# Cross-attention and a mixture of experts on one core: the rounded half of h in slots 0 to 11 made by ScalarE alone

## The diff under test

The list of slots in which ScalarE makes `h_hi` grows by 1, 3, 5, 7, 9 and 11 (`EXP` is 12). From slot 12 on the lists are as they were, and slot 12 itself stays with VectorE. The two lists steer four places: ScalarE's second Gelu pass, VectorE's cast, the semaphore that readers of `h_hi` wait for, and TensorE's wait before it writes `p_u` again.

```diff
-    ACT_HI = [slot for slot in range(0, U, 2) if slot != EXP]
+    ACT_HI = [slot for slot in range(U) if slot < EXP or (slot % 2 == 0 and slot != EXP)]
     DVE_HI = [slot for slot in range(U) if slot not in ACT_HI]
     POOL_LOW = [slot for slot in range(U) if (slot % 2 and slot < POWERS[0] and slot != 19) or slot in (0, 2, 4, 6, 10)]
```

## The computation

```python
x = x + xattn(layernorm(x), ctx, ctx, Wq, Wk, Wv)      # relu projections, softmax over 64 keys per head
xn = layernorm(x)
topk_weights, topk_indices = top_k(softmax(xn @ router_w), 4)
topk_weights = topk_weights / sum(topk_weights)
h = gelu(einsum('bsd,edh->bseh', xn, up_w))            # tanh approximation
expert_outputs = einsum('bseh,ehd->bsed', h, down_w)
out = x + sum(topk_weights * gathered(expert_outputs))
```

## Where the time went without the edit

| | before |
|---|---|
| time, median of 3 (lowest to highest) | 1233.53 us (1233.4 to 1236.88) |
| the profiled execution, its own time | 1236.63 us |
| its span in the profile | 1234.9 us |
| TensorE matmuls (PE) busy | 1116.6 us, 90% |
| VectorE (DVE) busy | 969.8 us, 79% |
| ScalarE (ACT) busy | 691.0 us, 56% |
| GpSimd (POOL) busy | 695.5 us, 56% |
| mean granted TensorE clock | 0.982 of full speed |

### Profiler output for the unedited kernel

One profiled execution on the slowest core, in us unless ns is written; L12 is line 12 of the kernel. 1 busy time (PEld: TensorE's weight loads), 2 busy tenths in 40 slices (PEclk: granted clock), 3 DMA queues, 4 the chain that ended last, 5 costly groups with the idle time before them and its releaser, 6 DMA issues.

```text
span 1234.9 us, 21323 instructions
## 1 busy us (share of the span) xinstructions
PE 1116.6 (90%) x5987; PEld 916.6 (74%) x5987; DVE 969.8 (79%) x1945; ACT 691.0 (56%) x1109; POOL 695.5 (56%) x550
## 2 busy tenths in 40 slices
PE   2366999999899989999999998999989999999997
PEld 2355878778687877878778787877778787787875
DVE  6546787887878788787788878798887979878776
ACT  3123656565565656556565654666556565656564
POOL 4015484655648465574756546475654747566684
PEclk9978999999999999999899998999999999999999
DMA  8463533515053351706336170442506244240000
GB/s 200 54 60 35 62 34 50 54 24 81 3 68 37 51 55 20 81 4 70 37 42 62 17 87 3 59 45 39 67 9 72 26 58 46 37 50 10 1 10 9
DMA packets 132955, 56.42 MB, mean 46 GB/s; under 512 B 86224, under 2 KB 131664, under 8 KB 132816
## 3 DMA queue, kind: packets, MB, share of 16 engines
q1 hardware_dynamic: 132432, 54.23, 36.2%
q0 software_dynamic: 384, 0.53, 0.4%
HBM read 12.78 MB, written 4.19 MB: 14 GB/s over the span
## 4 chain that ended last, share of the span: by engine, by line
issue 32%; POOL 26%; PE 25%; DVE 8%; SPq 5%; DMA 1%; ACT 1%; POOLq 1%; DVEq 0%; ACTq 0%
POOL h_lo L489 10%; POOL acc L479 8%; POOL expert_p L469 6%; PE p_m L951 5%; SPq L327 4%; PE p_s L933 3%; PE p_u L843 2%; PE p_u L845 2%; PE p_u L844 2%; PE p_y L843 2%; PE p_y L845 2%; PE p_y L844 2%; POOL rstd L445 2%; DVE xn L639 2%; PE p_s L917 1%
## 5 line engine op out<-in xcount | busy, mean ns | idle before, releaser
L489 POOL TENSOR_TENSOR h_lo<-h_full,h_hi 128x512 fp32r<-128x512 f32 x256 | 342.6, 1344 | 333.2 <-DVE h_hi L817 314.2
L567 ACT ACTIVATE h_full<-p_u 128x512 f32<-128x512 f32 x512 | 306.9, 599 | 354.3 <-PE p_u L845 343.6
L820 DVE TENSOR_TENSOR h_lo<-h_full,h_hi 128x512 fp32r<-128x512 f32 x256 | 243.3, 956 | 46.5 <-ACT h_hi L572 41.8
L843 PE MATMUL p_u<-x_hi,up_hi 128*128 128x512 f32 x512 | 218.5, 427 | 9.4 <-issue 9.4
L843 PE MATMUL p_y<-h_hi,dn_hi 128*128 128x512 f32 x512 | 206.5, 403 | 10.2 <-DVE h_lo L820 9.2
L845 PE MATMUL p_u<-x_hi,up_lo 128*128 128x512 f32 x512 | 203.3, 397 | 0.0
L844 PE MATMUL p_u<-x_lo,up_hi 128*128 128x512 f32 x512 | 202.7, 396 | 0.0
L845 PE MATMUL p_y<-h_hi,dn_lo 128*128 128x512 f32 x512 | 202.4, 395 | 0.0
L844 PE MATMUL p_y<-h_lo,dn_hi 128*128 128x512 f32 x512 | 201.6, 394 | 0.0
L817 DVE CAST h_hi<-h_full 128x512 fp32r<-128x512 f32 x272 | 129.8, 482 | 26.9 <-ACT h_full L567 24.8
L572 ACT ACTIVATE h_hi<-p_u 128x512 fp32r<-128x512 f32 x240 | 142.5, 594 | 0.0
(11 more groups left out here) (131 smaller groups left out, 1620.3 us busy)
## 6 DMA issues: line engine op xcount, KB each, us to landing
k_rows<-k_hi SPq DMA_DIRECT2D x128, 64.0 KB
k_rows<-k_lo SPq DMA_DIRECT2D x128, 64.0 KB
q_rows<-q_hi SPq DMA_DIRECT2D x124, 64.0 KB
q_rows<-q_lo SPq DMA_DIRECT2D x124, 64.0 KB
c_in<-in_ctx_dram SPq DMA_DIRECT2D x16, 256.0 KB, 8.8
x_in<-in_x_dram SPq DMA_DIRECT2D x16, 256.0 KB, 9.2
v_rows<-v_sb SPq DMA_DIRECT2D x64, 64.0 KB, 5.1
out_dram<-c_in SPq DMA_DIRECT2D x16, 256.0 KB, 7.8
```

The source lines that it names most:

```text
L489: nc.gpsimd.tensor_tensor(h_lo[:, slot % NH, :], h_full[:, slot % NH, :], f32(h_hi[:, slot % NH, :]), ALU.subtract).then_inc(h_lo_pool, 1)
L567: nc.scalar.activation(h_full[:, slot % NH, :], p_u[:, slot % 2, :], ACT.Gelu_apprx_tanh).then_inc(h_full_ready, 1)
L820: nc.vector.tensor_tensor(h_lo[:, slot % NH, :], h_full[:, slot % NH, :], f32(h_hi[:, slot % NH, :]), ALU.subtract).then_inc(h_lo_dve, 1)
L843: nc.tensor.matmul(out, lhs_hi, rhs_hi, start=start, stop=False)
```

## Forecast, written ahead of the run

TensorE was taken to bound the kernel, busy 1116.6 of 1234.9 us. From 1233.5 us, 8 us (0.6 per group, 14 groups) came off, giving 1225.5; 1.5 went back for waits elsewhere: 1227 us, range 1219 to 1236.

## On the chip

The kernel needs nearly the same time, 0.45% more.

The changed kernel is slower by 0.45%: 1241.21 us (median of 22 runs, 1234.68 to 1247.81) against 1235.99 us for the kernel before (median of 22, 1227.24 to 1243.27); ratio 1.0045, 95% interval 1.0024 to 1.0067. The forecast was 1227 us and faster, with 1236 us as the upper bound. A ratio here is the recorded one, and it can differ by up to 0.15% from the quotient of the two medians beside it; the 1233.53 us further up is the median of three of the 22 runs.

A forecast was written before the change was run, and what follows sets the result against it.

The forecast's parts named there:

- TensorE sets the time, and the sums of moved work don't: Whole kernel: 46 us of casts leave VectorE, 57 us of passes join ScalarE (about 748 us busy); neither sum changes the time.
- GpSimd gets its input earlier, but TensorE hardly ever waits for GpSimd, so this earns nothing: Odd slots: GpSimd gets input up to 3 us earlier without waiting for VectorE's queue; claimed gain nothing.
- Most of the wait for xn stays, 0.25 us of it go: TensorE's wait for xn: without the cast of slot 5, xn would start about 0.25 us earlier; most of the wait stays.
- The cast of slot 7 gives 0.34 us back at the next scores: VectorE's queue ahead of the next xT_lo and probs: without this cast, the wait that follows falls by about 0.34 us.
- 0.6 us per group, 8 us in all: Gain from removing the casts of slots 5 and 7: 0.6 us per group, 8 us over 14 groups with all stages.
- The way to a slower kernel: TensorE overwriting p_u in odd slots waits for ScalarE's second pass; a quarter exposed costs 14 us, giving 1248; held unlikely.

## Afterwards

### Why the prediction was wrong

**The main cause of the outcome.** The change is slower because GpSimd's h_lo of slot 1 moved in time, onto a cast and a copy of 32 elements with which VectorE prepares the router's weights. Those went from 0.18 to 1.2 us each in the ten groups in which TensorE then waited for the weights, about 2.0 us each time and 20.5 us in all (0.8 before). That is more than the 13.7 us that the change took off TensorE's wait for xn (35.0 to 21.3 over the whole span). With GpSimd held back in slot 1 until the weights are done, and nothing else altered in the change, the kernel took 1214.2 us, where the change took 1244.4 and the kernel before 1240.1 on the same chip; with slot 1 alone moved to ScalarE it took 1260.3.

**TensorE sets the time, and the sums of moved work don't.** Right. The row of second passes grew by 57 us, as forecast, and no row of TensorE's waits names a second pass. ScalarE's busy time was 732 us and not 748, since passes overlap at their ends; nothing hung on that.

**GpSimd gets its input earlier, but TensorE hardly ever waits for GpSimd, so this earns nothing.** This step failed. The loss comes from it, and so does the gain at xn that was larger than forecast. It asked only who waits for GpSimd through a semaphore. GpSimd acts on VectorE without one: in this kernel a cast and a copy of 32 elements lasted until the GpSimd instruction beside them ended (1.20 and 1.21 us, 0.18 before), and so did the addition of 4 elements that ends the variance (1.19 us with all slots but 1 moved, 1.35 with slot 3 alone moved, 0.17 where GpSimd is idle). A sum over 32 elements and a reciprocal of 4 did not: they took 0.19 and 0.18 us in the middle of GpSimd's h_lo. The Trainium skill, "SBUF — State Buffer", section "SBUF: two separate sides", says that GpSimd and a VectorE instruction in a 2-port performance mode, or one with two SBUF inputs beside a GpSimd instruction that reads SBUF, share one pair of ports as an exclusive lock: whichever starts first has it for its whole instruction, and the other fully blocks. For the cast and the copy the trace agrees: each starts behind the start of a GpSimd instruction and ends within 0.07 us of the end of an h_lo. Two things stay open: no trace shows that they ran in a 2-port mode, and with slot 3 alone moved the addition's record starts 0.03 us ahead of GpSimd's, and it was still the addition that took 1.35 us.

**Most of the wait for xn stays, 0.25 us of it go.** The sum's term was too small. (xn is the normed input of the next group, which waits for the variance on VectorE and a power on GpSimd.) Between 200 and 1160 us that wait fell from 18.3 to 6.1 us, or 1.0 us per group. The forecast read the order from group 7 (counted from 0), which follows a turn of the loop. There its 0.25 us came: the time of slot 7 fell from 2.78 to 2.53 us with the cast of slot 5 alone moved. In that group GpSimd had just finished when the variance came (0.08 us between the two). In most others GpSimd was still on h_lo of slots 3 and 4, late behind the cast of slot 3. In group 13 the variance ended at 1050.83 before the change and GpSimd began the power only at 1052.00. GpSimd before:

```profile
1050.75 1.31 POOL L489 TENSOR_TENSOR h_lo<-h_full,h_hi 128x512 fp32r<-128x512 f32 x1
1052.00 1.22 POOL L445 TENSOR_TENSOR rstd<-var_eps,minus_half 128x4 f32<-128x4 f32 x1
```

and after, where the variance ended at 1049.57:

```profile
1048.26 1.29 POOL L489 TENSOR_TENSOR h_lo<-h_full,h_hi 128x512 fp32r<-128x512 f32 x1
1049.65 1.02 POOL L445 TENSOR_TENSOR rstd<-var_eps,minus_half 128x4 f32<-128x4 f32 x1
```

The wait of 1.17 us for GpSimd's queue became 0.08. With slot 3 alone moved, the time from slot 7's first up matmul to slot 8's fell by 1.04 us in such a group (3.82 to 2.78); with slot 5 alone, the cast that the forecast blamed, by 0.19. Neither kernel was clear of the time before (both ratio 0.9988): with slot 3 alone, slot 6 lost 0.85 us to a variance that now ran beside an h_lo.

**The cast of slot 7 gives 0.34 us back at the next scores.** The size was right: slot 9 fell from 2.85 to 2.53 us in the group measured, and in nearly all others. It stayed at 2.85 or 2.86 with slot 1, 3 or 5 alone moved; slot 7 was not moved alone, so that its cast is the cause is argued and not shown. Slot 14 fell by 0.2 us, which was not forecast.

**0.6 us per group, 8 us in all.** Too small for the gain and blind to the loss. Without the collision at slot 2 (GpSimd held back) the group fell by 1.8 us (70.97 to 69.19) and the kernel by 26 us.

**The way to a slower kernel.** The forecast's was TensorE kept by the second passes from writing `p_u` again, 14 us if a quarter of them were exposed. It did not come: no such wait stands in the trace after. The kernel got slower by a way that was not on the list.

### What to carry to other kernels

When work leaves VectorE for ScalarE, look at when GpSimd will start its next instruction, and which small cast, copy or scalar addition of VectorE will then run beside it. An idle time of GpSimd beside a short chain of VectorE on the critical path may be what keeps that chain short. If such an overlap costs time, one semaphore wait on GpSimd can be cheaper than any move of work: here a wait of 0.66 us in a group gave 2.0 us back. Read the order of engines in every kind of group that the loop has: the one that the forecast was read from, behind a turn of the loop, had neither the late power nor the exposed collision.

### What the runs showed of the hardware

- A VectorE cast or copy of 32 elements per partition, or an addition of a constant to 4, took 0.17 to 0.19 us beside an idle GpSimd, and up to 1.35 us beside a GpSimd subtraction of 512, with its end within 0.07 us of GpSimd's. What was left of the GpSimd instruction, not the work of VectorE, set the price.
- A VectorE sum over 32 elements and a reciprocal of 4, all in SBUF, took 0.19 and 0.18 us whether GpSimd was at such a subtraction or idle.
- Waits of TensorE of 2.0 us were at times followed by a spell at the lower clock (0.60 of full speed granted over 3 us, matmuls at 0.63 us instead of 0.40), which added about 1.3 us to what the wait itself cost.
- In mid-run the turn of the loop cost TensorE about 2 us every second group, five times in all. Those five groups and the first one show no wait for the router's weights; the other ten of the sixteen do.
